# Transposing the second batch's quantised row tiles by DMA in a two-product kernel

## The diff under test

For tiles 8 to 15 the transposing matmuls and their evictions are gone. SyncE issues a DMA transpose from `rows` to `u1T_rows` for each, between its stores and loads: two behind half-step 1, two each in half-steps 2, 3 and 4. Each one waits for the one before to land. VectorE waits for the landing before it overwrites a `rows` buffer, and TensorE waits once, ahead of step 4, for all eight. Tiles 0 to 7 are transposed as before.

```diff
+        u1T_landed = sem("u1T_landed")
...
+            def transpose_x(m):
+                sp.wait_ge(u1_ready, m + 1)
+                if m > RT:
+                    sp.wait_ge(u1T_landed, 16 * (m - RT))
+                sp.dma_start(u1T_rows(1, m - RT, None).rearrange("p (t m) -> p t m", t=T), rows[:, m % 2],
+                             transpose=True).then_inc(u1T_landed, 16)
+
             for h in range(H1):
                 if h == 4:
                     load_weights(0)
                 for i in range(I):
                     store_x1(h, i)
                     load_ahead(h, i)
+                    if h == 1 and i == 3:
+                        transpose_x(RT)
+                        transpose_x(RT + 1)
+                    if h in (2, 3, 4) and i >= 2:
+                        transpose_x(RT + 2 * (h - 1) + i - 2)
...
                 elif y == 0:
-                    act.wait_ge(u1T_done, 2 * NT)
+                    act.wait_ge(u1T_landed, 16 * RT)
...
                     ctx_step(0)
-                    if s in (1, 2):
-                        transposed_x(h + 2, 0, 1)
-                        if h < 5:
-                            round_x(h + 3, 0, h + 5 if h < 3 else None)
-                        transposed_x(h + 2, 1, 1)
+                    if s in (1, 2) and h < 5:
+                        round_x(h + 3, 0, h + 5 if h < 3 else None)
...
                 dve.wait_ge(x_rounded, m + 1)
-                if not (isinstance(m, int) and m < 2):
+                if m - 2 >= RT:
+                    dve.wait_ge(u1T_landed, 16 * (m - 1 - RT))
+                elif m >= 2:
                     dve.wait_ge(u1T_done, m * 2 - 2)
...
-                if s % NC == 0:
-                    pe.wait_ge(u1T_ready, (j * I + (RT * b + i + 1)) * 2)
+                if s == 0:
+                    pe.wait_ge(u1T_ready, (j * I + i + 1) * 2)
+                if s == NC:
+                    pe.wait_ge(u1T_landed, 16 * RT)
...
-                            pe.wait_ge(u1T_ready, 2 * NT)
+                            pe.wait_ge(u1T_ready, 2 * RT)
...
-                        if s in (1, 2) and i < 2:
-                            transpose_x(h + 2, i)
```

## The computation

```python
def fake_quant(x, scale, zp):
    q = jnp.clip(jnp.round(x / s + z), 0.0, 255.0)
    return (q - z) * s
def xattn(x1, x2, ...):
    return jnp.matmul(fake_quant(x1, ...), fake_quant(x2, ...))
def ffn(x, weight_q3, weight_norm, bias):
    w = _block_dequantize_3bit(weight_q3, weight_norm).reshape(2048, 2048)
    return jnp.einsum('bsi,oi->bso', x, w) + bias

x = x + xattn(_layernorm(x), ctx, ...)
x = x + ffn(_layernorm(x), ...)
```

## The kernel as it stood

| | before |
|---|---|
| time, median of 3 | 1000.67 us (999.32 to 1002.37) |
| profiled execution | 1000.73 us, its span 998.7 us |
| TensorE matmul busy | 960.8 us, 96% of the span |
| VectorE busy | 523.8 us, 52% |
| ScalarE busy | 236.7 us, 24% |
| chain that ended last | TensorE 83%, VectorE 6%, DMA 4%, issue 3%, ScalarE 3% |

### Its profile

One profiled execution on the slowest core, in us unless ns is written; L12 is line 12 of the kernel. 1 busy time (PEld: TensorE's weight loads), 2 busy tenths in 40 slices (PEclk: granted clock), 3 DMA queues, 4 the chain that ended last, 5 costly groups with the idle time before them and its releaser, 6 DMA issues.

```text
span 998.7 us, 12344 instructions
## 1 busy us (share of the span) xinstructions
PE 960.8 (96%) x4856; PEld 441.1 (44%) x4856; DVE 523.8 (52%) x961; ACT 236.7 (24%) x150; POOL 1.6 (0%) x10
## 2 busy tenths in 40 slices
PE   0799999999999979999999999999999999999998
PEld 0454444444444444444444444444444444444443
DVE  5877856667875889795633515235153351531111
ACT  4786662423343122221111001010010100100000
POOL 0000000000000000000000000000000000000000
PEclk9999999999999989999999999999999999999999
DMA  8999977799859642114635435254352542423210
GB/s 314 329 347 335 333 247 244 259 325 304 295 139 212 160 105 74 43 54 140 162 110 126 95 96 127 63 126 98 91 135 54 126 101 88 97 50 84 63 42 32
DMA packets 131605, 155.45 MB, mean 156 GB/s; under 512 B 76016, under 2 KB 78064, under 8 KB 127344
## 3 DMA queue, kind: packets, MB, share of 16 engines
q1 hardware_dynamic: 50352, 102.52, 33.5%
q10 hardware_dynamic: 81216, 52.43, 19.5%
HBM read 104.60 MB, written 33.55 MB: 138 GB/s over the span
## 4 chain that ended last, share of the span: by engine, by line
PE 83%; DVE 6%; DMA 4%; issue 3%; ACT 3%; SPq 1%; ACTq 0%; DVEq 0%
PE acc L1063 21%; PE acc L1064 21%; PE acc L1062 21%; PE acc L1032 15%; PE acc L1037 1%; DMA scratch<-in_L_ffn_bias 1%; ACT full L394 1%; DVE bn_x L603 1%; DMA yT<-in_ctx 1%; DVE W L751 1%; DMA W<-in_x 1%; ACT full L402 1%; PE psC L1017 1%; DMA scratch<-in_L_ffn_weight_norm 1%; DVE W L765 1%
## 5 line engine op out<-in xcount | busy, mean ns | idle before, releaser
L1062 PE MATMUL acc<-W,yT 128*128 128x512 f16 x1024 | 388.1, 379 | 0.0
L1063 PE MATMUL acc<-W,yT 128*128 128x512 f16 x1024 | 388.1, 379 | 0.0
L1064 PE MATMUL acc<-W,yT 128*128 128x512 f16 x1024 | 388.1, 379 | 0.0
L930 DVE SCALAR_TENSOR_TENSOR resid<-acc,drv,resid 128x512 f32<-128x512 f32 x64 | 48.1, 752 | 353.5 <-PE acc L1064 352.9
L1032 PE MATMUL acc<-W 128*128 128x512 f16 x1024 | 232.9, 382 | 0.2 <-issue 0.2
L1062 PEld LDWEIGHTS acc<-W,yT 128*128 128x128 f16 x1024 | 100.2, 98 | 120.7 <-issue 0.2
L1064 PEld LDWEIGHTS acc<-W,yT 128*128 128x128 f16 x1024 | 100.2, 98 | 120.8
L1063 PEld LDWEIGHTS acc<-W,yT 128*128 128x128 f16 x1024 | 100.2, 98 | 120.5
L1032 PEld LDWEIGHTS acc<-W 128*128 128x128 f16 (+1 forms) x1024 | 97.9, 98 | 119.3 <-issue 11.3
L394 ACT ACTIVATE full<-yT,par,drv 128x2048 int16<-128x2048 f32 x32 | 66.8, 2088 | 39.3 <-DVE W L637 28.8
L666 DVE SCALAR_TENSOR_TENSOR resid<-acc,drv,resid 128x512 f32<-128x512 f32 x64 | 47.5, 744 | 44.9 <-PE acc L1037 33.9
(11 more groups left out here) (122 smaller groups left out, 490.8 us busy)
## 6 DMA issues: line engine op xcount, KB each, us to landing
yT<-in_ctx ACTq DMA_DIRECT2D x26, 1024.0 KB, 7.2
resid<-in_x SPq DMA_DIRECT2D x64, 256.0 KB, 5.4
x_scratch<-resid SPq DMA_DIRECT2D x64, 256.0 KB, 4.9
resid<-x_scratch SPq DMA_DIRECT2D x64, 256.0 KB, 3.9
out<-resid SPq DMA_DIRECT2D x64, 256.0 KB, 2.3
W<-in_x SPq DMA_DIRECT2D x8, 1024.0 KB, 9.5
W<-in_x ACTq DMA_DIRECT2D x8, 1024.0 KB, 8.0
yT<-in_ctx SPq DMA_DIRECT2D x6, 1024.0 KB, 13.6
```

What stands on the lines that cost most here:

```text
L930: STT(resid[:, i], acc[i][:, :], wexp, resid[:, i], ALU.mult, ALU.add).then_inc(tile_done, 1)
L1062: nc.tensor.matmul(acc[bank][:, :], yh, wh, start=(t == 0), stop=False)
L1063: nc.tensor.matmul(acc[bank][:, :], yh, wl, start=False, stop=False)
L1064: last = nc.tensor.matmul(acc[bank][:, :], yl, wh, start=False, stop=(t == T - 1))
```

## On the chip

Change in run time: +1.5%.

The changed kernel takes 1019.97 us (median of 4 runs, 1012.55 to 1027.83) against 1001.52 us (4 runs, 999.32 to 1005.36). The ratio is 1.0149, with a 95% interval of 1.0102 to 1.0196: slower by about 15 us. The slowest of the four, 1027.83 us, was in a slower state of the chip and is left out of the ratio. The profiled execution is the shortest of the four, 1012.55 us with a span of 1010.7 us, so the trace shows the loss at its smallest: 12.0 us of span.

A forecast was written before the change was run, and what follows sets the result against it. TensorE was taken to bound the kernel where the change acts; removed transposes save 7.2 us, hidden evictions and added transfers count nothing: 1000.67 - 7.2 = 993.5 us, 8 times in 10 between 990 and 999 us.

The forecast's parts named there:

- The gain: TensorE, second batch's transposes: sixteen per tile take 0.89 to 0.90 us, eight tiles 7.2 us, all on the path setting the end.
- The stages behind: Gaps around 350 us, hanging on work that starts from TensorE's progress, were expected to move forward whole.
- eight transfers fit: Added DMA transposes: 2.4 us issue, 4 to 6 us each, two per half-step of about 17 us, unread before second batch.
- SyncE has room: SyncE's queue in the transposes' stretch: 95.6 us spent waiting for finished tiles, so its order has room for the transfers.
- The rival: Full DMA engines: transfer 12 us instead of 5, pair 24 per 17 us half-step, VectorE waits; 1008 us; slower 0.09.
- 7 us of slack: In the rival: about 7 us taken off the loss of three half-steps at 7 us each, giving 1008 us.

## Looking back

### Why the prediction was wrong

The forecast was 993.5 us: 7.2 us less than before for the matmuls that go, and nothing for the eight transfers that come. The kernel became some 15 us slower instead.

**What was right.** The gain was of the size forecast: with three quarters of what ScalarE's queue loads of `ctx` left out, so that the DMA engines had room, the stretch of the transposes was 5.4 us shorter, with 1.62 us of waiting left. The stages behind did move with TensorE: the whole change of the span, 12.0 us, had arisen before step 3.

**The main cause.** The transposes cost more DMA time than the stretch had to spare, and each holds the queue that issues it for 1.9 to 7.4 us. The DMA share went from 0.92 and 0.93 to 1.06 between 75 and 125 us; SyncE's queue was held for 17.0 us by the first two; the residual tiles stored and loaded by that queue, and by those engines, came late; VectorE, which had never waited for them in this stretch, waited 14.2 us for them and 13.3 us for the transposes to land, and TensorE 16.0 us for VectorE. Slower matmuls after those waits cost some 4.4 us more. Those 20.4 us, less the 7.2 us saved, are nearly the whole of the 13.6 us by which the stretch grew in the trace. What shows it: with the `ctx` loads of ScalarE's queue cut to a quarter, and the engines 78% and 69% busy between 75 and 125 us instead of 92% and 93%, the same change turned from some 15 us slower into 2.8 us faster.

**The step that failed first: eight transfers fit, so their cost was put at nothing.** By half of a transfer twice as large, in another stage, the prediction took 2.4 us to issue and 4 to 6 us to land. The medians were 3.5 and 6.1 us, but the first took 13.7 us to land and an issue up to 7.4 us. The size was taken from a stretch where the engines were 44% busy (470 to 690 us) and used for one where they were 92 to 93%. The queue's own packets tell the work: the two pages' lines for SyncE's queue are packets, MB and share of sixteen engines' span, before and after.

```profile
q1 hardware_dynamic: 50352, 102.52, 33.5%
```

```profile
q1 hardware_dynamic: 66992, 106.71, 35.9%
```

The same queue with the `ctx` loads cut, with matmuls and with DMA transposes:

```profile
q1 hardware_dynamic: 50352, 102.52, 34.0%
```

```profile
q1 hardware_dynamic: 66992, 106.71, 36.5%
```

The first pair is 16,640 packets of 252 bytes apart, and 0.359 x 1010.7 - 0.335 x 998.7 = 28 us of all sixteen engines, 3.5 us a transpose. This is an estimate, in which packets that wait count too: by the second pair it is 0.365 x 996.1 - 0.340 x 1001.2 = 23 us, 2.9 us each. In the 50 us from 75 to 125 us, with 7 to 8% to spare, there was room for 3.75 us of it (8% and 7% of 25 us); four of the eight were issued there and need 12 to 14 us. With the `ctx` loads cut, the room there was 13 us (22% and 31% of 25 us). The prediction quoted the 92 to 93% and did not set the transfers against what was left. Adding 8 MB of plain copies in this stretch, on a queue of their own, cost 9.3 us, of which about 7 by late residual loads.

**The second: SyncE has room.** The prediction read 95.6 us of waiting for finished tiles between 60 and 240 us as room in the queue. That waiting time was no room: each residual tile goes through store, landing, load and landing before VectorE can use the buffer again. The same list of the kernel before had the line that says so, and it was not used:

```profile
SPq L224 <- DMA x_scratch<-resid: 52.0, 21, 5.4
```

Twenty-one times the next load stood waiting for a store to land. Holding the queue once for 15.7 us, nearly the length of the first pair, with nothing transferred, cost 5.1 us.

**The rival.** The prediction's other case came nearest: engines so full that a transfer takes 12 us and a pair 24 us, longer than a half-step of 17 us, for 1008 us; slower had a chance of 0.09. The first transfer did take 13.7 us to land, and the first pair held its queue for 17.0 us, but the median landing was 6.1 us. That case had VectorE wait for the transposes alone, 13.3 us here, and left out the residual loads, 14.2 us in the same stretch. Its 7 us of slack had no figure behind it.

The Trainium skill's page "DMA: Bandwidth & Descriptors", section "Issuing engines are not separate DMA queues", says that transfers of all issuing engines run on the same sixteen DMA engines, so that initiating them from several engines at once saves only the time that it takes to initiate one, "which is usually small relative to the DMA itself". The first half agrees here: with ScalarE's queue as issuer the DMA share was 1.06 and 1.09 between 75 and 125 us, as full as with SyncE's, and the kernel took 1029.4 us. The second does not hold for these transposes: the issue took 3.5 us of the 6.1 us to landing, and 7.3 us of 11.3 from ScalarE's queue, so where it is issued decides what stands still.

**What stays open.** How the 20.4 us divide between held queue and crowded engines: alone a held queue cost 5.1 us and added copies 9.3, about 7 without their own wait, and the two act on the same chain. All eight transposes placed between 125 and 200 us, where the engines were 72 to 78% busy, were not tried.

### What to carry to other kernels

Before moving work to DMA, read the DMA share of the very stretch, and compare the new transfers' engine time with what is left of it, not with the mean over the span. Count a DMA transpose as blocking its queue while it is issued (3.5 us at the median here, 7.4 at most), and look at what stands behind it in that queue; a queue's waiting time is room only if nothing waits for what it issues next.

### What was not expected of the hardware

The issue time of a DMA transpose was not fixed: 4.8 us for a block twice the size in the second product, where the engines were 44% busy; 1.9 to 7.4 us for the smaller block here, at a share of 1.02 to 1.06, and 3.5 to 9.8 us when the queue did not wait for the landing in between. Removing that wait did not free the queue: two issues took 17.8 us without it and 17.0 us with it.

A transposed MB took more of the DMA engines than a loaded one. By the estimates above, 4.19 MB of transposes took 23 to 28 us of all sixteen engines, 5.5 to 6.7 us per MB; cutting 20.4 MB of `ctx` loads took the share of their queue from 19.5% of 998.7 us to 14.0% of 1001.2, which is 55 us or 2.7 us per MB.

Some short idle times of TensorE cost more than their length: after waits of 4.9 and 4.8 us sixteen matmuls took 4.99 and 6.04 us instead of 3.62, beginning in windows whose mean granted clock was 0.93 and 0.92, a mix of the 2.4 and 1.2 GHz levels. After the wait of 3.78 us sixteen matmuls took 3.63 us.
